# A long convolution on TensorE: adding the spill from a sequence's first tile inside the convolution's own sums

### What does this kernel compute?

```python
def _L0_attn_ref(x, A, Bp, Cp, Dp, Wg, bg, gamma, beta):
    gate = jax.nn.sigmoid(jnp.einsum('bld,ed->ble', x, Wg) + bg)
    xg = x * gate
    def step(s, xt):
        s = jnp.einsum('bdn,dnm->bdm', s, A) + xt[..., None] * Bp
        y = jnp.einsum('bdn,dn->bd', s, Cp) + Dp * xt
        return (s, y)
    _, ys = jax.lax.scan(step, s0, jnp.moveaxis(xg, 1, 0))
    y = jnp.moveaxis(ys, 0, 1) + xg
    ...
x = x + _L0_attn_ref(xn, ...) + _L0_ffn_ref(xn, ...)   # the second is a top-2 mixture of 8 experts
...
x = x + _L1_attn_ref(xn, ...) + _L1_ffn_ref(xn, ...)   # linear attention, low-rank feed-forward
```

### What was edited?

The convolution's product is split in two halves of 128 lags. The first takes a tile's own columns as before. The second takes lags 128 to 255 with other weights, `xp`: a copy in which the column of a sequence's second tile holds its first tile, and the column of a first tile is zero. Both add up in the same 128 columns of PSUM, so a group fills one bank, not two. ScalarE fills `xp` with one more strided copy per group and evicts one bank, not two. The turn-back becomes four transposes. The matrix `next_tile` goes; `xp` is zeroed at the start by GpSimd. To make room, `scan_mask` of the second layer shares `xp[0]` and is filled after the last convolution, ahead of GpSimd's gathers; `z` and `sts` share other buffers.

```diff
-        conv = [mid[:, i:i + 1024].rearrange("p (k t) -> p k t", k=CHD // 4) for i in (3072, 0, 1024)]
+        conv = [mid[:, i:i + 512].rearrange("p (k t) -> p k t", k=CHD // 4) for i in (3072, 0, 1024)]
+        xp = [sb(f"xp{b}", [P, CHD, TILES]) for b in range(2)]
...
-            heads = scan_mask[:, :].rearrange("p (a h) -> p a h", h=H)
-            pool.memset(heads[:, :, 1:], 1.0)
-            pool.memset(heads[:, :, 0:1], 0.0)
-            pool.memset(next_tile[:, 0::2], 0.0)
-            pool.memset(next_tile[:, 1::2], 1.0)
+            for t in xp:
+                pool.memset(t[:, :, :], 0.0)
...
-            keep(next_tile, next_tile[:, :], [[-1, P]], 1, 1, ALU.is_equal)
...
+            pool.wait_ge(s_ssm_done, GROUPS)
+            heads = scan_mask.rearrange("p (a h) -> p a h", h=H)
+            pool.memset(heads[:, :, 1:], 1.0)
+            pool.memset(heads[:, :, 0:1], 0.0).then_inc(s_heads_ready, 1)
             for r in range(4):
                 pool.wait_ge(s_st_out[r], 16 * len(BATCHES[r::4]))
...
             def convolve(g, at=5):
                 for d in range(CHD):
                     k, c = d // 4, d % 4
-                    last = mm(bank[at + k // 2][TILES * c:TILES * c + TILES, SEQ * (k % 2):SEQ * (k % 2) + SEQ], xc[b][:, d, :], toep[g % 3][:, d, :],
-                              start=True, stop=True, tile_position=(0, TILES * c))
+                    own = bank[at][TILES * c:TILES * c + TILES, P * k:P * k + P]
+                    mm(own, xc[b][:, d, :], toep[g % 3][:, d, 0:P], start=True, stop=False, tile_position=(0, TILES * c), skip_group_check=True)
+                    last = mm(own, xp[b][:, d, :], toep[g % 3][:, d, P:SEQ], start=False, stop=True, tile_position=(0, TILES * c), skip_group_check=True)
...
             def back(g, at=7, w=0):
                 for k in range(CHD // 4):
                     cols = slice(P * k, P * k + P)
-                    mm(bank[at][:, cols], conv[w][:, k, 0:P], ident[:, :], start=True, stop=False)
-                    last = mm(bank[at][:, cols], conv[w][:, k, P:SEQ], next_tile[:, :], start=False, stop=True)
+                    last = nc.tensor.transpose(bank[at][:, cols], conv[w][:, k, :], ident[:, :])
...
             def channels(g):
-                copy(xc[g % 2][:, :, :], xg_all[:, :, bass.ds(CHD * g, CHD)].rearrange("p t d -> p d t")).then_inc(s_xc_ready, 1)
+                rows = xg_all[:, :, bass.ds(CHD * g, CHD)]
+                copy(xc[g % 2][:, :, :], rows.rearrange("p t d -> p d t"))
+                copy(xp[g % 2].rearrange("p d (s i) -> p d s i", i=2)[:, :, :, 1], rows.rearrange("p (s i) d -> p d s i", i=2)[:, :, :, 0])\
+                    .then_inc(s_xc_ready, 1)
...
             def convolved(g, at=5, w=0):
-                for i in range(2):
-                    last = copy(conv[w][:, 2 * i:2 * i + 2, :], bank[at + i][:, :].rearrange("p (k t) -> p k t", k=2))
-                last.then_inc(s_conv_ready, 1)
+                copy(conv[w], bank[at][:, :].rearrange("p (k t) -> p k t", t=P)).then_inc(s_conv_ready, 1)
```

More of the change, by code:

```diff
@@ L96, in two_layer_kernel @@
         flip = sb("flip", [P, P])
-        next_tile = sb("next_tile", [P, P])
         big = sb("big", [P, BLK * (2 * P + NI + NJ)])
@@ L131, in two_layer_kernel @@
         vem = sb("vem", [P, 2 * GT])
-        sts = sb("sts", [P, 2, 2 * GT, 6])
+        sts = stats[:, 0:4 * GT, :].rearrange("p (s i) k -> p s i k", s=2)
         rstd12 = sb("rstd12", [P, 3 * GT])
@@ L177, in two_layer_kernel @@
         causal = sb("causal", [P, P])
-        scan_mask = sb("scan_mask", [P, GW])
-        z = sb("z", [P, GT, H])
+        scan_mask = xp[0][:, :, :].rearrange("p d t -> p (d t)")
+        z = lanef[:, :, :, :].rearrange("p a k t -> p (a k t)")[:, 0:GT * H].rearrange("p (q h) -> p q h", q=GT)
         Hf = mid[:, 0:2048].rearrange("p (c t) -> p c t", c=FC)
@@ L270, in two_layer_kernel @@
         s_y_ready = sem("y_ready")
+        s_heads_ready = sem("heads_ready")
         s_pool_chain = sem("pool_chain")
@@ L922, in channels @@
                     act.wait_ge(s_rev_ready, GROUPS)
-                copy(xc[g % 2][:, :, :], xg_all[:, :, bass.ds(CHD * g, CHD)].rearrange("p t d -> p d t")).then_inc(s_xc_ready, 1)
+                    act.wait_ge(s_masks, 1)
+                rows = xg_all[:, :, bass.ds(CHD * g, CHD)]
+                copy(xc[g % 2][:, :, :], rows.rearrange("p t d -> p d t"))
+                copy(xp[g % 2].rearrange("p d (s i) -> p d s i", i=2)[:, :, :, 1], rows.rearrange("p (s i) d -> p d s i", i=2)[:, :, :, 0])\
+                    .then_inc(s_xc_ready, 1)
             def convolved(g, at=5, w=0):
@@ L1030, in guarded @@
                 act.wait_ge(s_den_ready, g + 1)
-                nc.scalar.activation(z[:, :, :], z[:, :, :], ACT.Identity, bias=eps_sb[:, 0:1]).then_inc(s_eps_added, 1)
+                nc.scalar.activation(z, z, ACT.Identity, bias=eps_sb[:, 0:1]).then_inc(s_eps_added, 1)
             def attention_out(g):
@@ L1415, in key_sums @@
                 dve.wait_ge(s_f_ready, 2 * g + 2)
-                v.tensor_tensor_scan(cumK, scan_mask[:, :], FE[g % 2][:, 1, :], 0.0, ALU.mult, ALU.add).then_inc(s_cumk_ready, 1)
+                if not g:
+                    dve.wait_ge(s_heads_ready, 1)
+                v.tensor_tensor_scan(cumK, scan_mask, FE[g % 2][:, 1, :], 0.0, ALU.mult, ALU.add).then_inc(s_cumk_ready, 1)
             def weigh(g):
@@ L1426, in denominator @@
                     dve.wait_ge(s_attn_ready, g)
-                v.tensor_reduce(z[:, :, :], denprod.rearrange("p (q h d) -> p q h d", q=GT, h=H), AXX, ALU.add).then_inc(s_den_ready, 1)
+                v.tensor_reduce(z, denprod.rearrange("p (q h d) -> p q h d", q=GT, h=H), AXX, ALU.add).then_inc(s_den_ready, 1)
             def invert(g):
                 dve.wait_ge(s_eps_added, g + 1)
-                v.reciprocal(z[:, :, :], z[:, :, :]).then_inc(s_z_ready, 1)
+                v.reciprocal(z, z).then_inc(s_z_ready, 1)
             def attention(g):
@@ L1437, in attention @@
                 v.tensor_tensor(attn.rearrange("p (c e) -> p c e", e=DH), big[:, 0:512].rearrange("p (c e) -> p c e", e=DH),
-                                z[:, :, :].rearrange("p q (h a) -> p (q h) a", a=1).broadcast_to(shape), ALU.mult).then_inc(s_attn_ready, 1)
+                                z.rearrange("p q (h a) -> p (q h) a", a=1).broadcast_to(shape), ALU.mult).then_inc(s_attn_ready, 1)
             def delivered(g):
```

### What does the profiler show before the change?

One profiled execution on the slowest core, in us unless ns is written; L12 is line 12 of the kernel. 1 busy time (PEld: TensorE's weight loads), 2 busy tenths in 40 slices (PEclk: granted clock), 3 DMA queues, 4 the chain that ended last, 5 costly groups with the idle time before them and its releaser, 6 DMA issues.

```text
span 523.9 us, 9098 instructions
## 1 busy us (share of the span) xinstructions
PE 451.5 (86%) x2698; PEld 323.3 (62%) x2698; DVE 363.7 (69%) x974; ACT 271.4 (52%) x646; POOL 308.3 (59%) x293
## 2 busy tenths in 40 slices
PE   0899977899999999999997058949997989899975
PEld 0898977788798898989995023315352534345333
DVE  4997888121654564565766775776998899897971
ACT  0324684557676677567645026724673747555300
POOL 6100004755576777677721779798989898766600
PEclk9999998799999999999999557969998999999995
DMA  8895000139486376372412110101010101000001
GB/s 188 215 307 153 2 1 21 46 104 312 155 225 180 106 205 197 107 192 67 68 41 72 50 51 0 46 16 31 29 37 26 41 20 41 21 1 20 10 10 42
DMA packets 57903, 45.26 MB, mean 86 GB/s; under 512 B 9632, under 2 KB 54176, under 8 KB 57856
## 3 DMA queue, kind: packets, MB, share of 16 engines
q1 hardware_dynamic: 53312, 35.37, 22.9%
q0 software_dynamic: 4544, 9.32, 8.2%
HBM read 35.17 MB, written 9.50 MB: 85 GB/s over the span
## 4 chain that ended last, share of the span: by engine, by line
PE 55%; POOL 22%; DVE 9%; issue 9%; ACT 2%; DMA 1%; SPq 1%; ACTq 0%; POOLq 0%; DVEq 0%
PE psum L712 13%; PE psum L723 13%; POOL w_sb L503 11%; POOL xg_all L531 5%; PE psum L806 5%; PE psum L575 3%; PE psum L576 3%; POOL rstd L514 2%; PE psum L810 2%; PE psum L677 2%; PE psum L699 2%; PE psum L597 2%; DMA x_all<-in_x 1%; POOL toep L531 1%; PE psum L663 1%
## 5 line engine op out<-in xcount | busy, mean ns | idle before, releaser
L457 POOL DMA_INDIRECT xt<-rows,source x62 | 60.6, 978 | 73.4 <-DVE source L1279 44.7
L503 POOL DMA_INDIRECT w_sb<-slots_out,pos x64 | 65.1, 1017 | 26.8 <-issue 26.8
L712 PE MATMUL psum<-xT,mid 128*128 128x256 f32 x312 | 76.0, 388 | 1.2 <-ACT mid L959 0.7
L723 PEld LDWEIGHTS psum<-w_sb,mid 128*128 128x128 f32 x624 | 75.7, 192 | 1.9
L723 PE MATMUL psum<-w_sb,mid 128*128 x624 | 75.8, 275 | 0.0
L959 ACT ACTIVATE mid<-psum,b_sb 128x256 f32<-128x256 f32 x156 | 61.4, 477 | 6.0 <-PE psum L712 2.3
L712 PEld LDWEIGHTS psum<-xT,mid 128*128 128x128 f32 x312 | 57.6, 195 | 8.4 <-issue 2.1
L1333 DVE TENSOR_TENSOR xt<-psum,xt 128x256 f32<-128x256 f32 x31 | 13.2, 424 | 68.2 <-PE psum L723 67.9
L575 PE MATMUL psum<-big 128*128 128x128 f32 (+5 forms) x224 | 47.0, 293 | 12.8 <-POOL big L414 11.8
L1405 DVE TENSOR_TENSOR toep<-psum,xn_all 128x1024 f32<-128x1024 f32 x32 | 38.8, 1219 | 21.0 <-PE psum L810 13.8
L576 PE MATMUL psum<-big 128*128 128x128 f32 (+2 forms) x224 | 45.2, 285 | 0.0
(11 more groups left out here) (213 smaller groups left out, 981.2 us busy)
## 6 DMA issues: line engine op xcount, KB each, us to landing
big<-impulse_responses SPq DMA_DIRECT2D x3, 2048.0 KB, 8.3
toep<-impulse_responses SPq DMA_DIRECT2D x3, 2048.0 KB, 11.8
w_sb<-in_w SPq DMA_DIRECT2D x8, 512.0 KB, 8.3
xn_all<-impulse_responses SPq DMA_DIRECT2D x2, 2048.0 KB
slots_out<-xt SPq DMA_DIRECT2D x7, 512.0 KB, 3.7
x_all<-in_x SPq DMA_DIRECT2D x4, 512.0 KB, 6.3
rows<-xn_all SPq DMA_DIRECT2D x4, 512.0 KB, 5.7
out_x<-mid SPq DMA_DIRECT2D x8, 256.0 KB, 2.3
```

Of the source, the lines that this page charges most:

```text
L457: pool.indirect_dma_start(out=xt(j)[:, q, :], out_offset=None, in_=xn_dram.ap(), in_offset=bass.IndirectOffsetOnAxis(ap=source[:, MQ * j + ...
L503: pool.indirect_dma_start(out=dst[:, t, :], out_offset=None, in_=slots_out.ap(), in_offset=bass.IndirectOffsetOnAxis(ap=pos[:, k, t:t + 1] ...
L712: last = mm(bank[h][:, MW * c:MW * c + MW], w1s[:, j % 2, f:f + P], xT[:, j % 2, :], start=True, stop=True)
L723: last = mm(bank[2 + j % 2][:, P * q:P * q + P], hT[:, j % 2, c, P * q:P * q + P], w2_sb[:, bass.ds(e, 1), c, :].rearrange("p a d -> p (a ...
```

### What were the times without the change?

| | before |
|---|---|
| time, median of 3 runs | 525.45 us (524.99 to 529.76) |
| profiled execution, its own time | 525.76 us |
| its span | 523.9 us |
| mean granted TensorE clock | 0.936 |
| PE busy | 451.5 us (86%) |
| PEld busy | 323.3 us (62%) |
| DVE busy | 363.7 us (69%) |
| POOL busy | 308.3 us (59%) |
| ACT busy | 271.4 us (52%) |
| chain that ended last, by engine | PE 55%, POOL 22%, DVE 9%, issue 9%, ACT 2% |

### What happened to the run time?

New time over old: 0.9861, so faster.

With the change the kernel took 519.43 us (median of 4 runs, 519.04 to 520.30). The kernel before, run beside it, took 527.61 us (4 runs, 524.99 to 530.62). The measured ratio is 0.9861, 95% interval 0.9820 to 0.9902, so the change made the kernel 1.4% faster. The quotient of the two medians alone would be 0.9845: two of the four executions before took about 525 us and two about 530 us, and 19 more executions of that kernel, taken with the experiments, have a median of 526.85 us.

What follows compares the result with a forecast made beforehand. TensorE was taken to set the pace in the expert loop; turn-backs saving 6.75 us and convolutions costing 7.25 us summed to +0.5 us, about 526 us. It predicted 525.5 us, range 519 to 529.

Steps and rivals of the forecast that it cites:

- The way to faster: Expert loop: each convolution stays at 1.86 us, giving 518.7 us; faster by over 1% got chance 0.24.
- this term: Turn-backs in the expert loop: four transposes take about 0.44 us, not 1.79 us, removing 1.35 us each, 6.75 us in all.
- The step that failed: Convolutions in the expert loop: 64 records raise each from 1.86 to 3.3 us, +1.45 us, +7.25 us in the loop.
- a floor: Convolution records: a weight load and its product take at least about 55 ns when narrow, read from the response product's 62 ns.
- The fear about order: Convolution: four records in a row per strip stop the overlap, 7.1 us each, 545 us; slower by over 1% chance 0.08.
- off the chain: ScalarE: one eviction lost and one copy gained per group, outside the chain of waits, so nothing added to the sum.
- The late mask and the last groups: After the expert loop: mask and last three groups stay hidden, as the last convolution ends at 282.84, gathers begin at 287.76 us.

### Why was the prediction wrong, and what the change did?

The kernel became 1.4% faster (519.43 against 527.61 us, ratio 0.9861). The prediction said no change: 525.5 us, range 519 to 529, and 519.43 us lies at the lower edge of that range. The way to faster that it named, a convolution that stays at 1.86 us, would have given 518.7 us, and it gave faster by over 1% a chance of 0.24.

**The main cause.** A turn-back stands on the chain of waits in the expert loop, with TensorE as the engine that sets the pace, and there are five of them. It fell from eight products, 16 records in 1.79 us, to four transposes, 4 records in 0.44 us. Put back alone, into the changed kernel, eight products took the whole gain away (526.68 us, ratio to the kernel before 0.9995). Put alone into the kernel before, with the spill from a sequence's first tile left out, the four transposes gave 517.82 us (ratio 0.9821). In the changed kernel four products in place of the four transposes gave part of the gain (523.06 us). The prediction had this term right: 1.35 us five times.

**The step that failed.** The prediction charged the convolution 3.3 us in place of 1.86 us, because its 32 records became 64. It took 62 ns a record, from a product with 32 moving columns elsewhere in the kernel, for a floor that a weight load and its product can't pass, assumed about 55 ns for narrow weights (64 records at 55 ns are 3.5 us, a little over the 3.3 us), and feared that four records in a row on one strip would keep the strips from overlapping. Measured: 64 records in 1.96 us, 31 ns each, so +0.10 us a convolution and not +1.45 us. The 7.25 us over five convolutions, which were to eat the 6.75 us of the turn-backs, were 0.5 us. Cut once more into 128 records of 64 columns and given to the four strips in turn, the convolution took 1.92 us, 15 ns a record. On one strip after the other 64 records at 0.11 us, what a record of 128 columns takes on the whole array, would be 7.1 us, so the four strips do overlap. The same columns took 1.86, 1.96 and 1.92 us in 32, 64 and 128 records: as long as the strips take turns, the time goes with the columns here and not with the records.

So the price of a record in one place was charged to the whole engine. The 32 records that it was read from all write the same 64 rows of PSUM, one after another, while the convolution has four strips at work side by side. Counted by strip, the change's 16 records in 1.96 us take 122 ns each, and the 32 records of 64 columns in 1.92 us take 60 ns each. A floor of about 60 ns for a record on one strip is therefore not excluded by these runs; it would not have bound the change's records. The trace before held the warning: in the expert loop a record of 256 columns takes 0.22 us on the whole array (1.73 us / 8), in the convolution one of 256 columns took 58 ns, about a quarter.

The fear about order was right in kind and wrong in size: with 8 narrow records in a row on one strip the same 128 records took 4.4 us and the kernel 535.72 us, but the change's 4 in a row of 128 columns lost next to nothing. Why 8 of 64 columns stall where 4 of 128 don't was not measured.

The Trainium skill, TensorEngine Tiling (Array Packing), Instruction Overhead, gives each matmul about 60 cycles however few columns it has. At the full 2.4 GHz that these stretches were granted (a granted clock of 1.00 from 145 to 268 us) this is 25 ns, an estimate from the page's figure, and 128 records would be 3.2 us by that page if it held for each record and for the engine as a whole; the trace disagrees with that reading, with 1.92 us on four strips, and doesn't test the figure for one strip, where a record took 60 ns. The same page, under Key Properties, says that tiles load weights and multiply in parallel; the 15 ns a record agree with it.

**ScalarE was not off the chain everywhere.** The prediction put ScalarE's new copies off the chain and so left them out of the sum. In most of the loop that holds. But the copies for groups 0 and 1 stand together between the products that reverse the tokens for the convolution and tile 7's first products, and TensorE waits for ScalarE there; with these two copies left out the stretch fell from 7.37 to the old 6.30 us, so they cost 1.07 us.

**The late mask and the last groups stayed hidden**, as the prediction said: the mask that GpSimd now fills after the last convolution was ready at 276.75 us, and the gathers began at 281.04 us, after the last store.

**The sum in the profiled executions.** Turn-backs 5 x -1.35 = -6.75 us, convolutions 5 x 0.10 = +0.5 us, the two early copies +1.07 us, and -0.17 us that was there before the reversal: -5.35 us. The loop's last product ended at 268.51 against 273.91 us, -5.40 us. The lines are of the timeline, the first before and the second after.

```profile
270.18 3.73 PE L723 MATMUL psum<-w_sb,mid 128*128 x32
```

```profile
264.78 3.73 PE L724 MATMUL psum<-w_sb,mid 128*128 x32
```

The gathers began 6.72 us earlier; the other 1.3 us lies between VectorE's last rows and the first gather, 4.00 us in the execution before and 2.69 us after. It is the landing of the last store, which the gathers wait for: 3.1 us before (first line) and 1.8 us after (second line, size in KB, us from issue to landing).

```profile
slots_out<-xt SPq DMA_DIRECT2D x1, 128.0 KB, 3.1
```

```profile
slots_out<-xt SPq DMA_DIRECT2D x1, 128.0 KB, 1.8
```

In five of the six other kernels, with and without the late mask, this store landed in 1.8 to 2.3 us and the gap was 2.67 to 3.20 us, each time 0.8 to 0.9 us more than the landing (in the sixth, the long convolutions held the gathers). One of the five had the eight products of before in its turn-backs and landed in 2.3 us, so the 3.1 us looks like that one execution's and not like work of the change; why it was longer there is open. From the first gather on the two executions are alike (236.1 and 236.3 us). That the time came so near the 518.7 us of the way to faster is in part luck: 0.5 and 1.07 us that this way left out were nearly made up for by that 1.3 us.

### What carries over to other kernels?

Ask first which records stand on the chain and how many columns they stream: transposes of the summed result are far cheaper than products that also add, if the sum can be made earlier. A product cut in two costs little on column strips when the columns stay the same and the strips take turns; a per-record cost read from records that follow one another in one place isn't the price of a record on strips that work side by side, so count the records and columns of one strip. When one engine sets the pace, look for the places where several small jobs of another engine bunch up: two copies of 0.64 us cost 1.07 us there, while the later ones added nothing that the sum of the loop shows.

### What did the runs show of the hardware?

- In this convolution the order of the records mattered more than their number: the same 128 records of 64 columns took 4.4 us with 8 in a row on a strip and 1.92 us with 2 in a row, and 64 records of 128 columns took 1.96 us with 4 in a row.
- A float32 transpose of 128 x 128 took 0.11 us on the chain, a product of the same size 0.22 us: it leaves one record where the product leaves two.
